# Two transformer layers on one core: seams between stages reworked, and another interleaving order in the recurrent stage

**Profile.** How to read it: one execution, slowest core, us unless ns; L and a number is a source line. 1 busy time by engine, 2 the same in 40 slices (tenths; PEclk the granted TensorE clock), 3 DMA queues, 4 the chain that set the end, 5 groups by cost and what they waited for, 6 DMA issues and landing times. The chain is left out here.

```text
span 1644.2 us, 22832 instructions
## 1 busy us (share of the span) xinstructions
PE 1375.5 (84%) x7040; PEld 872.2 (53%) x7041; DVE 746.0 (45%) x1763; ACT 474.3 (29%) x1011; POOL 463.4 (28%) x609
## 2 busy tenths in 40 slices
PE   4499999998599999699999980978787865888993
PEld 2255555554466645466666650455555564455662
DVE  6767777773531111022222225285858563522224
ACT  2346666665120111021122111303030301103331
POOL 0023333332006000122222211233333321345772
PEclk9769999998879999899999995999999975899996
DMA  2122222220191000201111115200000003302235
GB/s 102 25 57 65 54 59 54 52 46 3 42 407 43 1 0 0 67 26 38 38 35 35 38 39 184 97 1 1 1 0 1 1 1 99 71 1 77 96 96 185
DMA packets 48269, 92.07 MB, mean 56 GB/s; under 512 B 12700, under 2 KB 25180, under 8 KB 46044
## 3 DMA queue, kind: packets, MB, share of 16 engines
q1 hardware_dynamic: 37884, 68.46, 13.3%
q0 software_dynamic: 10304, 22.59, 4.5%
HBM read 69.05 MB, written 21.97 MB: 55 GB/s over the span
## 5 line engine op out<-in xcount | busy, mean ns | idle before, releaser
L451 DVE TENSOR_REDUCE attn_neg<-attn_bank_s 128x1 f32<-128x384 f32 (+3 forms) x352 | 208.1, 637 | 92.7 <-PE attn_bank_s L524 83.9
L479 ACT ACTIVATE attn_PT<-attn_bank_e 128x512 f32<-128x512 f32 (+1 forms) x352 | 180.6, 564 | 99.4 <-PE attn_bank_e L538 89.0
L1168 PE MATMUL m0r_gu<-m0w_up,m0r_xgT 128*128 x468 | 176.5, 527 | 0.0
L522 PE MATMUL attn_bank_s<-attn_KT,attn_QT 72*128 72x384 bf16 (+3 forms) x512 | 143.6, 315 | 5.7 <-DMA attn_KT<-attn_q 5.7
L966 PE MATMUL m0s_gu<-m0s_XT,m_w_shared_gu 128*128 (+1 forms) x320 | 140.8, 601 | 0.0
L538 PE MATMUL attn_bank_e<-attn_QT,attn_KT 75*128 75x256 bf16 (+3 forms) x512 | 128.4, 305 | 0.7 <-ACT attn_PT L479 0.3
L1168 PEld LDWEIGHTS m0r_gu<-m0w_up,m0r_xgT 128*128 128x128 f32 x468 | 86.9, 192 | 78.2 <-issue 76.2
L419 POOL TENSOR_SCALAR_AFFINE_SELECT attn_PT<-attn_PT 128x512 f32<-128x512 f32 x128 | 81.5, 637 | 157.7 <-ACT attn_PT L479 157.7
L1118 DVE TENSOR_TENSOR m0r_h<-m0r_silu,m0r_gu 128x640 f32<-128x640 f32 x39 | 32.0, 821 | 186.3 <-ACT m0r_silu L1092 186.3
L524 PE MATMUL attn_bank_s<-maskq,identb 128*128 128x128 bf16 x512 | 104.0, 228 | 0.0
L966 PEld LDWEIGHTS m0s_gu<-m0s_XT,m_w_shared_gu 128*128 128x128 f32 x320 | 61.6, 193 | 76.0 <-issue 75.8
(11 more groups left out here) (282 smaller groups left out, 2440.1 us busy)
## 6 DMA issues: line engine op xcount, KB each, us to landing
m0w_up<-m_up SPq DMA_DIRECT2D x8, 1280.0 KB, 17.1
attn_QT<-attn_q SPq DMA_DIRECT2D x48, 192.0 KB
m1w_up<-m_up SPq DMA_DIRECT2D x4, 1408.0 KB, 13.1
m0r_pair<-m_y SPq DMA_DIRECT2D x16, 256.0 KB, 3.6
m1r_pair<-m_y SPq DMA_DIRECT2D x16, 256.0 KB, 4.1
attn_q<-attn_SQ SPq DMA_DIRECT2D x16, 240.0 KB, 2.4
m_w_down_early<-m_down SPq DMA_DIRECT2D x4, 768.0 KB, 26.5
m_w_down_early<-m_down SPq DMA_DIRECT2D x4, 704.0 KB
```

The source lines that it names most:

```text
L451: dve.tensor_reduce(neg[:, g % 2].rearrange("p (a i) -> p a i", i=ST)[:, a0:a1, i], by_head(bank_s[at % BANKS_S], a1 - a0, (i + 1) * P), A ...
L479: act.activation(PT[:, (ST * g + j) % PTS, a0 * width:a1 * width], bank_e[at % BANKS_E][:, 0:(a1 - a0) * width], ACT.Exp, scale=SCALE).the ...
L522: pe.matmul(bank[:, at0:at0 + width], QT[0:STACK, m % RING, a, half, i * P:(i + 1) * P], KT[0:STACK, m % RING, half, 0:width], start=True, ...
L1168: mm = pe.matmul(gu[:, i, 0:n], xgT[:, u % 2, c * P:(c + 1) * P], W["up"][:, bass.ds(e, 1), c, col:col + n].rearrange("p a n -> p (a n)"), ...
```

**Starting point.**

- median of 3 runs: 1646.93 us (1646.79 to 1650.57)
- profiled execution: 1645.96 us, span 1644.2 us
- PE busy: 1375.5 us, 84% of the span
- DVE busy: 746.0 us, 45%
- ACT busy: 474.3 us, 29%
- POOL busy: 463.4 us, 28%
- mean granted clock of PE: 0.916 of full speed

**Reference program.**

```python
x = x + _L0_attn_ref(_layernorm(x), wq, wk, wv, wo)           # 32 heads of 8, causal
x = x + _L0_ffn_ref(_layernorm(x), ...)                       # sigmoid router, top 2 of 8, 2 shared
x = x + _L1_attn_ref(_layernorm(x), ...)                      # token shift, mixes, wkv6, group norm
x = x + _L1_ffn_ref(_layernorm(x), ...)                       # softmax router, top 2 of 16, shared

def step(S, inp):                                             # wkv6, per head, 512 steps
    r_t, k_t, v_t, d_t = inp
    kv = k_t[..., :, None] * v_t[..., None, :]
    y = einsum('bhj,bhji->bhi', r_t, S + u[None, :, :, None] * kv)
    return (d_t[..., None] * S + kv, y)
```

**Change tried.** Semaphores of finished blocks are kept in a list and cleared only when more than 64 have gathered; the raising is spread over five engines. The separate layer norm blocks ahead of both mixtures and of the recurrent stage go: the mixtures make the norm at their start, and the recurrent stage takes over the first mixture's loading and adding of pairs, batch by batch (`combine`), with batch 0 ahead of its front and batches 1 to 3 between pieces of the front of batch 0. The mixtures' first four gathers move from the start of the routed block to the end of the block before it. Their router turns two tiles a time and makes logits by expert, turned back afterwards. In the last block 5 of 16 tiles are scaled on ACT and added on POOL. One attention segment stands earlier in its list. WEAVE gets another order: a front segment between any two of the seven levels.

```diff
     def clear(self):
-        self.nc.clear_and_free_semaphores(self.sems)
-        self.nc.all_engine_barrier()
+        RETIRED.extend(self.sems)
+        if len(RETIRED) > 64:
+            self.nc.clear_and_free_semaphores(RETIRED)
+            self.nc.all_engine_barrier()
+            RETIRED.clear()
...
-    for sem in sems:
-        nc.sync.sem_inc(sem, UP)
+    engines = (nc.sync, nc.gpsimd, nc.scalar, nc.vector, nc.tensor)
+    for i, sem in enumerate(sems):
+        engines[i % len(engines)].sem_inc(sem, UP)
...
-WEAVE = "FFFBFBBBBBBBFBFBFBFBBFFBFFB"
+WEAVE = "FFFB" + 6 * "FB" + "BBFBBFBBFBB"
...                                                   # shared block of a mixture
+            pool.wait_ge(s["row_made"], UP + 3)
+            for j in range(AHEAD):
+                gather(pool, route, d, j)
...
             for T in range(TILES):
+                dve.bn_aggr(mean_var[:, T, :], ln["halves"][:, T, :]).then_inc(s["aggr_made"], 1)
+            dve.wait_ge(s["aggr_made"], UP + TILES)
+            dve.tensor_scalar(veps[:], mean_var[:, :, 1], LN_EPS, None, ALU.add).then_inc(s["veps_made"], 1)
+            dve.wait_ge(s["root_made"], UP + 1)
+            dve.reciprocal(rstd[:], root[:]).then_inc(s["rstd_made"], 1)
...
+            for c in range(DC):
+                for b in range(B):
+                    mm = pe.matmul(ybank[0][32 * b:32 * b + 32, :], W["router"][:, c, :], XT[:, c, b * S:(b + 1) * S],
+                                   start=c == 0, stop=c == DC - 1, skip_group_check=True)
+            mm.then_inc(s["by_expert"], 1)
+            pe.wait_ge(s["lT_made"], UP + 1)
+            for t in range(ST):
+                mm = pe.transpose(ybank[1][:, t * P:(t + 1) * P], lT[:, t * P:(t + 1) * P], ident[:])
...                                                   # recurrent stage
-        block.sync(W["load_rest"])
+        @block.sync
+        def _(sp):
+            def pairs_of(b):
+                for T in range(ST * b, ST * (b + 1)):
+                    sp.dma_start(pair[T], pair_of(W["y"], T)).then_inc(paired[b], 16)
+
+            pairs_of(0)
+            W["load_first"](sp)
+            for b in range(1, B):
+                pairs_of(b)
+            W["load_rest"](sp)
...
+            def combine(b):
+                tiles = range(ST * b, ST * (b + 1))
+                dve.wait_ge(paired[b], 16 * ST)
+                for k in range(2):
+                    for t, T in enumerate(tiles):
+                        if k:
+                            dve.wait_ge(summed, 2 * ST * b + t + 1)
+                        dve.scalar_tensor_tensor(X[:, T, :], pair[T][:, k * D:(k + 1) * D], W["weight"][:, T, k:k + 1],
+                                                 X[:, T, :], ALU.mult, ALU.add).then_inc(summed, 1)
+                for t, T in enumerate(tiles):
+                    dve.wait_ge(summed, 2 * ST * b + ST + t + 1)
+                    dve.bn_stats(in_halves[:, T, :], X[:, T, :]).then_inc(in_halved, 1)
+                for T in tiles:
+                    dve.wait_ge(in_halved, T + 1)
+                    dve.bn_aggr(mean_var[:, T, :], in_halves[:, T, :]).then_inc(aggr_made, 1)
...
+            combine(0)
+            variances(0, 1)
+            deviations(1, 0, 1)
...                                                   # in DVE's front(b): after xn, after xx, after the second mix
+                if b == 0:
+                    combine(1)
...
-                layer_norm_stats(nc, X, "ln1", ln, ln["halves"] if 0 in run else None)
...
-                    layer_norm_stats(nc, X, "ln2", ln, ln["halves"] if 1 in run else None, meanwhile={"sync": load_first, "gpsimd": zero_mixes})
...
-                layer_norm_stats(nc, X, "ln3", ln, ln["halves"] if 2 in run else None)
```

More of the change, by code:

```diff
@@ L40 @@
 UP = 1
+RETIRED = []
 class Shop:
@@ L301, in _ @@
             pairs(pe, both, lambda b, half: None)
-SLOT = [("E", 0, 0), ("T", 0, 6), ("S", 0, 2), ("E", 1, 0), ("C", 3, -1), ("S", 1, 2), ("E", 2, 0), ("M", 0, 1), ("L", 0, 5), ("L", 1, 4),
[1 row of a table removed]
+SLOT = [("E", 0, 0), ("T", 0, 6), ("S", 0, 2), ("E", 1, 0), ("C", 3, -1), ("S", 1, 2), ("E", 2, 0), ("S", 2, 2), ("M", 0, 1), ("L", 0, 5), ("L", 1, 4),
[1 row of a table added]
         ("S", 4, 2), ("E", 5, 0), ("S", 5, 2), ("E", 6, 0), ("S", 6, 2), ("E", 7, 0), ("C", 1, 0), ("N", 0, -1), ("V", 0, 0),
@@ L670, with pair_of, gather @@
 MOE1 = Experts("m1", 16, 176, 88, 352, softmax=True, early=2)
+def pair_of(y, T):
+    return y[2 * T * P:2 * (T + 1) * P, :].rearrange("(p k) n -> p (k n)", k=2)
+def gather(pool, route, d, j):
+    pool.indirect_dma_start(out=route["xg"][:, j % AHEAD, :], out_offset=None, in_=d["xn"],
+                            in_offset=bass.IndirectOffsetOnAxis(route["token"][:, j:j + 1], 0)
+                            ).then_inc(route["gathered"][j % AHEAD], 16)
 def moe_shared_and_routing(nc, m, X, W, consts, ln, route, loads):
@@ L687, in moe_shared_and_routing @@
         silu = sb("silu", [P, 2, 512])
+        lT = silu[:, 0, :]
+        veps = sb("veps", [P, TILES])
+        root = sb("root", [P, TILES])
         scores = sb("scores", [P, TILES, E])
@@ L716, in moe_shared_and_routing @@
         tbank = [ps(f"tbank{i}", [P, 512]) for i in range(2)]
-        names = ["xn_made", "x_turned", "XT_made", "logits", "tables", "scored", "topped", "chosen", "ranked",
-                 "totals", "prefix", "placed", "row_init", "rows_put", "rows_back", "row_made", "expert_made",
+        names = ["aggr_made", "veps_made", "root_made", "rstd_made", "xn_made", "x_turned", "XT_made", "logits", "tables", "scored", "topped", "chosen", "ranked",
+                 "by_expert", "lT_made", "totals", "prefix", "placed", "row_init", "rows_put", "rows_back", "row_made", "expert_made",
                  "g_psum", "silu_made", "h_made", "y_psum", "x_made"]
@@ L767, in _, with by_batch @@
             for T in range(TILES):
+                dve.bn_aggr(mean_var[:, T, :], ln["halves"][:, T, :]).then_inc(s["aggr_made"], 1)
[3 more added lines that the diff above has]
+            dve.reciprocal(rstd[:], root[:]).then_inc(s["rstd_made"], 1)
+            dve.wait_ge(s["rstd_made"], UP + 1)
+            for T in range(TILES):
                 dve.tensor_scalar(xn[:, T, :], X[:, T, :], mean_var[:, T, 0:1], rstd[:, T:T + 1],
                                   ALU.subtract, ALU.mult).then_inc(s["xn_made"], 1)
-            logits = ybank[0][:, 0:TILES * E].rearrange("p (t e) -> p t e", e=E)
+            logits = ybank[1][:].rearrange("p (t b e) -> p b t e", b=B, e=32)[:, :, :, 0:E]
             wide = [P, TILES, E]
+            def by_batch(tile):
+                return tile.rearrange("p (b t) e -> p b t e", b=B)
             if m.softmax:
-                dve.wait_ge(s["logits"], UP + TILES)
-                dve.tensor_reduce(small[:, 0, :], logits, AX_X, ALU.max).then_inc(s["scored"], 1)
+                dve.wait_ge(s["logits"], UP + 1)
+                top_logit = small[:, 0, :].rearrange("p (b t) -> p b t", b=B)
+                dve.tensor_reduce(top_logit, logits, AX_X, ALU.max).then_inc(s["scored"], 1)
                 dve.wait_ge(s["scored"], UP + 1)
-                dve.tensor_tensor(rank[:], logits, small[:, 0, :].unsqueeze(2).to_broadcast(wide),
+                dve.tensor_tensor(by_batch(rank[:]), logits, top_logit.unsqueeze(3).to_broadcast([P, B, ST, E]),
                                   ALU.subtract).then_inc(s["scored"], 1)
@@ L786, in _ @@
             else:
-                dve.wait_ge(s["logits"], UP + TILES)
-                dve.tensor_scalar(rank[:], logits, -88.0, None, ALU.max).then_inc(s["scored"], 1)
+                dve.wait_ge(s["logits"], UP + 1)
+                dve.tensor_scalar(by_batch(rank[:]), logits, -88.0, None, ALU.max).then_inc(s["scored"], 1)
                 dve.wait_ge(s["scored"], UP + 2)
@@ L882, in add @@
                 dve.tensor_tensor(pick(X, T), ybank[t % 2][:, 0:D], pick(X, T), ALU.add).then_inc(s["x_made"], 1)
-            dve.wait_ge(s["x_turned"], UP + TILES)
+            dve.wait_ge(s["x_turned"], UP + TILES // 2)
             dve.wait_ge(stored, 16 * B)
@@ L911, in _ @@
         def _(act):
[L912 to L915, removed]
+            act.wait_ge(s["veps_made"], UP + 1)
+            act.activation(root[:], veps[:], ACT.Sqrt).then_inc(s["root_made"], 1)
+            for i in range(TILES // 2):
+                act.wait_ge(s["x_turned"], UP + i + 1)
+                act.activation(XT[:, :, 2 * i * P:2 * (i + 1) * P], tbank[i % 2][:].rearrange("p (c n) -> p c n", c=DC),
                                ACT.Copy).then_inc(s["XT_made"], 1)
+            act.wait_ge(s["by_expert"], UP + 1)
+            act.activation(lT[:], ybank[0][:], ACT.Copy).then_inc(s["lT_made"], 1)
             if m.softmax:
@@ L932, in _ @@
         def _(pe):
-            for T in range(TILES + 1):
-                if T < TILES:
+            for i in range(TILES // 2):
+                if i >= 2:
```

(138 more changed lines are left out.)

**Predicted.** Bound first by serial hand-overs at the seams, then by PE and DVE taking turns in the recurrent stage. From 1647 us, minus 18 (recurrent seam), minus 18 (other seams, clears, tail), plus 9 (new order): 1620 us, range 1600 to 1640.

**After the run.** The edit hardly moved the run time (+0.44%).

| | before | after |
|---|---|---|
| median of 13 runs | 1646.93 us | 1654.36 us (1650.12 to 1660.59) |
| ratio after/before | | 1.0044, 95% interval 1.0029 to 1.0060 |
| span of the profiled execution | 1644.2 us | 1649.1 us |

The account below looks back on a forecast made before the run.

Parts of the forecast that it names:

- the other changes: All changes but the segment order: 18 us net at the seam into the recurrent stage, 18 us elsewhere.
- the price of the order: Recurrent stage: the new order of segments was charged 3 us for each of three batches, 9 us.
- The 41 and 40: Lengths in us given to a batch's levels and rest before the change, out of 81 us for the batch.
- The seam into the recurrent stage: PE's idle stretch ahead of the recurrent stage, 42.2 us: PE was to start near 998, 24 us earlier.
- The charge of 6 us for the adds: First front of the recurrent stage: adds of the other three batches, some 5.5 us each on DVE, charged 6 us.
- The two early gathers: Start of each mixture: a gather issued ahead of the block change was to save about 3 us in each.
- the fewer clears and its merged norm: Seams outside the recurrent stage: fewer clears to save 4 us, the norm merged into its reader perhaps 3 us.
- The router: Router of the mixtures: its change was taken as neutral.
- The shared tail: Tail of the kernel, shared out among engines: to save 2 us.
- the strongest way to slower: Recurrent stage: rest does not shrink, levels exceed 56 us, three batches lose 45 us, 1656 us; slower overall had chance 0.07.

**Why the prediction was wrong.**

**The main cause.** The forecast was 1620 us and the measured time is 1654 us because the new order of segments costs 36 us in the recurrent stage: with the old order put back and all else changed, the kernel took 1618.8 us, and the kernel before with only the new order took 1683.1 us against 1646.8. A batch's back consists of its seven levels and of the rest: output tiles, group norm and output projection. In the second of the three batches that run beside the next batch's front the levels grew from 30.7 to 48.9 us, and the rest shrank only from 51.1 to 46.6, a loss of 13.6 us; the first and the third lost some 9 and 13 us. The order had been priced at 9 us, so it makes 27 us of the miss of 34; the rest of the miss lies in the other changes, which gain 28 us where 36 had been forecast.

**The step that failed: the price of the order, 9 us.** The prediction let the levels go from 41 to 46 us and the rest from 40 to 38. The 41 and 40 came from cutting a batch into equal halves in the windows. The levels in truth took 31 us and the rest 51, so part of what belongs to the rest of a batch was counted to the levels of the next. The cut hid two things. First, 18 us of PE's work moved into the levels and not 11, and the levels grew by all of it. Second, the rest was the place with room: in the last batch, with no front beside it, it took 38 us, so of the 51 us some 13 at most could come back when the front's work left. Even that would not have paid for 18 us in the levels.

**Levels do not take up front work for nothing.** The idle time of PE in the levels of a batch (7.7 us with the old order, 7.2 with the new) looked fillable. It is the hand-over of a recursion: PE makes a product, DVE and POOL multiply with it, PE makes the next. A front segment between two levels hands work to the same two engines, ahead of the next level's, as a stretch of the changed kernel's timeline shows (start, duration in us):

```profile
1240.43 2.32 POOL L1492 TENSOR_TENSOR rwkv_xf<-rwkv_tmp,rwkv_xs 128x512 f32<-128x512 f32 x2 [4.00 <-DVE rwkv_tmp L1607]
...
1241.72 1.30 DVE L1649 TENSOR_TENSOR rwkv_K<-rwkv_K,rwkv_tot 128x256 f32<-128x256 f32 x1
...
1242.92 1.47 POOL L1512 TENSOR_TENSOR rwkv_R<-rwkv_R,rwkv_tot 64x256 f32<-64x256 f32 x2 [0.17 <-POOL rwkv_xf L1492]
...
1243.84 1.13 PE L1934 MATMUL rwkv_bank<-rwkv_R,rwkv_K 128*128 128x128 f32 x8 [2.48 <-POOL rwkv_R L1512]
```

POOL first adds the front's mix (rwkv_xf, 2.32 us), then does the level's product (rwkv_R, 1.47 us), and PE stands 2.48 us for it. DVE's busy time in the levels rose by 12.8 us, from 29.6 to 42.4. That is more than was moved, since the rest lost only 8.9 (27.1 to 18.2): the same multiplication takes 1.30 us beside POOL's mix, and its mean rose, as the groups by line show, of the old order put back first and then of the changed kernel (busy us, mean ns, idle before):

```profile
L1649 DVE TENSOR_TENSOR rwkv_K<-rwkv_K,rwkv_tot 128x256 f32<-128x256 f32 x56 | 31.9, 570 | 0.0
```

```profile
L1649 DVE TENSOR_TENSOR rwkv_K<-rwkv_K,rwkv_tot 128x256 f32<-128x256 f32 x56 | 38.5, 688 | 0.0
```

The Trainium skill, SBUF — State Buffer, section Who interferes with whom, says that a DVE instruction with two SBUF inputs contends with a GpSimd instruction that reads SBUF; the 570 and 688 ns agree with it. How the 18 us split among PE's own length, POOL's order of work and DVE's slower operations was not taken apart. With only the first two mixes moved into the levels, where PE's busy time then rose by 4.4 us, the levels grew by 6.9 us and the kernel took 1636.3 us, so the cost is there from the first segments on.

**The rest could hardly shrink.** It is a chain of four output tiles, each but the first waiting for a state that DVE makes, and then of the group norm. With few front segments left there, PE meets that chain bare, here at the end of one batch of the changed kernel:

```profile
1302.19 2.34 POOL L1523 TENSOR_TENSOR rwkv_z<-rwkv_z,rww_gamma 128x1024 f32<-128x1024 f32 x1 [30.73 <-DVE rwkv_z L1725]
1304.61 2.34 POOL L1526 TENSOR_TENSOR rwkv_z<-rwkv_z,rww_beta 128x1024 f32<-128x1024 f32 x1
...
1307.08 1.23 DVE L1731 TENSOR_TENSOR rwkv_z<-rwkv_z,rwkv_G 128x1024 f32<-128x1024 f32 x1 [4.88 <-POOL rwkv_z L1526]
...
1308.36 1.97 PE L1845 MATMUL rwkv_bank<-ident,rwkv_z 128*128 128x128 f32 x8 [12.34 <-DVE rwkv_z L1731]
```

PE stands 12.34 us; with the old order that wait was about 0.5 us in the three batches that have a front beside them. Moving the last three front segments into this place brought the wait down to 1.5 to 2 us and gave 15 of the 36 us back (1639.8 us). The rest then ran at a granted clock of 0.64, where the changed kernel had 0.71 and the old order 0.97, and PE took 35.3 us in place of 29.7 for the changed kernel's work there. Four matmuls whose result nobody reads, ahead of each of three output tiles, raised the clock to 0.83 and made the kernel faster still, 1634.2 us, although PE did more. The remaining 15 us to the 1618.8 of the old order are the 18 us by which the levels grew, less the 11 us by which the rest shrank (51.1 to 39.7): 6.8 us in the second batch, 2.2 in the first, and 6.1 from the third's first turn to the turn of the last batch's group norm.

**What was right and what was off in the seams.** The sum was forecast at 36 us and is 28, but its terms were off by more than that, both ways. The seam into the recurrent stage was forecast to shorten by 24 us and did by 21 (PE's idle time 42.2 to 20.8 us). The charge of 6 us for the adds between pieces of the first front was too small: from its first turn to the next batch's first turn it took 53.3 us where it had taken 43.1, so 10 us. The two early gathers, forecast at 3 us each, gave nothing: PE's waits there went from 11.1 and 7.0 us, ended by the gathers, to 11.4 and 10.4, ended by the barrier. POOL now issues the four gathers ahead of that barrier, in the first mixture until 668.0 us, where PE's last product had ended at 662.0 and PE goes on at 673.4.

The first mixture starts 13.2 us earlier (PE's first turn there at 431.0 in place of 444.2), where 7 us had been given to the fewer clears and its merged norm. More than half of the 13.2 us stands in the attention stage, at a change that the prediction gave no term: one segment of attention was moved, and PE's waits there for POOL fell by 7.4 us (kernel before, then the changed one; the segment was not varied alone):

```profile
PE attn_bank_x L566 <- POOL attn_nm L435: 8.4, 30, 1.0
```

```profile
PE attn_bank_x L573 <- POOL attn_nm L442: 1.0, 1, 1.0
```

The router, taken as neutral, was not. From the last mixture's first turn to its first product of the shared experts the kernel before took 20.0 us, and the changed kernel with the old order put back 10.4:

```profile
1381.63 0.69 PE L939 MATMUL m1s_tbank<-ident,m1s_work 128*128 128x128 f32 x2 [8.42 <-DVE m1s_work L768]
...
1401.59 8.51 PE L966 MATMUL m1s_gu<-m1s_XT,m_w_shared_gu 128*128 128x512 f32 x16
```

```profile
1352.88 4.27 PE L980 MATMUL m1s_tbank<-ident,m1s_work 128*128 128x128 f32 x20 [7.12 <-DVE m1s_work L800]
...
1363.24 7.03 PE L1010 MATMUL m1s_gu<-m1s_XT,m_w_shared_gu 128*128 128x512 f32 x16
```

The shared tail, forecast to gain 2 us, lost 3: from the first load of a pair to the end it took 25.5 us in that run (1590.8 to 1616.3) in place of 22.2 (1622.0 to 1644.2). So from the turn of the last batch's group norm to the end the gains and losses cancel, 276.6 us with the old order put back and 277.1 before, and that the sum came within 8 us of its forecast is partly luck.

**The other side as it was told.** The prediction named, as the strongest way to slower, that the rest does not shrink while the levels stretch, at 1656 us. In kind that is what happened, at 1654 us, and all ways to slower together got a chance of 7%. That the figure lies so close is partly luck: the batches lost 36 us and not 45, and the seams gained 28 and not 36.

**Interleaving, and beside what.** The Trainium skill, Perfetto Trace Analysis, section Optimization Strategy, says that where the most-contended engine changes over time, interleaving such regimes may improve performance. No run here contradicts it: the old order already put the front's PE work beside the stretch that had room, where PE was busy 43.3 of 51.1 us. This case shows what it costs beside a chain of hand-overs on engines that the front needs as well: its whole length (18.1 us of PE's work, levels 18.1 us longer) or more (4.4 us, levels 6.9 us longer).

**What to carry to other kernels.**

Before work is moved into idle time of an engine, cut the stage at its real boundaries in the trace (the first instruction of the next part, not equal times), and ask for each part what its length would be without the work: a part that is close to its chain's length gives little back when work leaves it. In this case idle time between the steps of a recursion was not filled by work that passes through the engines that make the recursion's next step; work for PE alone was not tried there. When front work is taken off a chain of small matmuls, look at the granted clock of that chain too.

**What was not expected of the hardware.**

Adding PE work shortened the kernel: 12 unread 128 by 256 matmuls a batch raised the granted clock of a stretch of small matmuls from 0.64 to 0.83 and took it from 43.3 to 39.7 us in the profiled executions, and the kernel's median from 1639.8 to 1634.2 us. A DVE multiplication of 256 columns took 0.41 us in the median and up to 1.30 us beside a POOL addition, and its mean rose by 21% (570 to 688 ns) with nothing but the order changed.
